# Top two of sixteen experts by sorted-eight operations, small operations moved off VectorE, and another order of the middle and the tail

### What does this kernel compute?

```python
h = layernorm(x) * (1 + ca) + sa
xc, z = split(h @ in_proj_w.T + in_proj_b)
xs = silu(causal_conv(xc)); A = -exp(clip(A_log, -5, 2))
Bm = xs @ B_w.T + B_b; Cm = xs @ C_w.T + C_b
dt = clip(softplus(xs @ dt_w.T + dt_b), 0.001, 0.2)
state = clip(state * exp(dt * A) + dt * B * x, -10, 10)     # a scan over t, for each of D x N
y = sum_n(C * state) * silu(z)
x = x + ga * (layernorm(y @ out_w.T + out_b + h) * ln_g + ln_beta)
h = layernorm(x) * (1 + cb) + sb
logits = h @ Wg; mask = top 2 of 16 (ties: the lower index)
gates = softmax(where(mask, logits, -inf))
y = sum_e gates[e] * ((silu(h @ W1[e] + b1[e]) * (h @ W11[e] + b11[e])) @ W2[e] + b2[e])
x = x + gb * (y + shared_expert(h))
```

### What was edited?

The gates: instead of copies, reductions and comparisons over 16 columns, VectorE takes the eight largest of each row of 16 logits in order (max) and their positions (max_index), reading PSUM directly, twice each for the two tiles of 128 positions, and builds the gates from the first two. The exponential is taken of the difference of the second and the first alone, in half 1 as a power on GpSimd. The small operations that prepare half 1 (clip, centre, kap, U) and the seeds of its groups are done on GpSimd, and ScalarE copies the seeds into place. The second norm of half 0 goes to ScalarE. The four first gate rows are loaded by one transfer. The low parts of the weights, but for two experts, are made on GpSimd in the tail. The order of the list changes in the middle, around the end of the scan, in the tail and at the end. Fewer warming matmuls are issued. The table of silu is loaded before the logits of half 1. The residual of the output projection is issued ahead of the last sums of the scan. The shared experts' sum is added to acc by VectorE after some experts of the tail, and the last expert is added straight to the result.

```diff
-DEDICATED, LOWS = 4, [0, 0, 0, 1, 3]
+DEDICATED, LOWS, LOW_FROM = 4, 2, 2
...
-        out += [("gate_t", 1)] * (x == NE + SHARED)
-        out += [("second", x)] + [("acc_from", 1)] * (x == NE + SHARED) + [("acc", x - 1)] * (x > NE + SHARED)
-        return out + [("lo", DEDICATED + LOWS[-1] + x - NE)] * (x - NE < NE - DEDICATED - LOWS[-1])
+        e = x - NE
+        out += [("gate_t", 1)] * (e == 4) + [("b2", 1)] * (e == 5)
+        out += [("second", x)] + [("acc", x - 1)] * (e > SHARED) + [("acc_shared", 1)] * (e == 7)
+        low = DEDICATED + LOWS + e - LOW_FROM
+        return out + [("lo", low)] * (DEDICATED + LOWS <= low < NE)
...
-                  7: [("sums", 1)], 8: [("mods", 0)], 9: [("guards", 0)], 10: [("bias", 0)], 12: [("brows", 0)],
-                  14: [("bias_low", 0)], 16: [("res", 0)]}.get(u, [])
+                  7: [("clip", 1)], 8: [("mods", 0), ("sums", 1)], 9: [("guards", 0), ("centre", 1)], 10: [("bias", 0), ("ratios", 1)], 11: [("u", 1)], 12: [("brows", 0)],
+                  14: [("bias_low", 0)], 16: [("res", 0)], 17: [("seeds", 0)]}.get(u, [])
...
-    first = [([], [("gate_y", 0), ("mid0", 0)]),
-             ([("warm", 6), ("mid1", 0)], [("mid2", 0), ("warm", 6)]),
-             ([("mid3", 0), ("logits", 0), ("h1", 0), ("h1", 1)], [("mid4", 0), ("mid4b", 0), ("act1", 0), ("act1", 1)]),
-             ([("mid5", 0), ("gate_t", 0)], [("h11", 0)] + q(0) + q(1) + h1(2) + h1(3) + [("gate_rows", 0)])]
+    first = [([("seeds", 1)], [("gate_y", 0), ("mid0", 0)]),
+             ([("warm", 6), ("mid1", 0)], [("mid2", 0), ("warm", 6), ("norm2", 0)]),
+             ([("mid3", 0), ("logits", 0), ("h1", 0)], [("mid4", 0), ("act1", 0)]),
+             ([("h11", 0), ("mid5", 0), ("gate_t", 0)], q(0) + h1(1) + [("gate_rows", 0)] + q(1) + h1(2) + h1(3))]
...
-            items += unit(u, weights + first[v][0], None, first[v][1], [("norm2", 0)] * (v == 2))
+            items += unit(u, weights + first[v][0], None, first[v][1])
...
-    items += [("prod", NU - 1)] + sums(NU) + [("gate_y", 1), ("res", 1)]
+    items += [("prod", NU - 1), ("res", 1)] + sums(NU) + [("gate_y", 1)]
     rest = [[("hid", y)] + [("h11", y + 1)] * (y + 1 < NE) + [("second", y)] for y in range(x, NE)]
-    mids = [[("mid0", 1), ("second", x - 1)], [("mid1", 1)], [("mid2", 1)], [("norm2", 1), ("mid3", 1)]]
-    for j, m in enumerate(mids):
-        items += m
-        if rest:
-            items += rest.pop(0)
-            if not rest:
-                items += [("warm", 6)]
-        if j < 3:
-            items += [("hi", e) for e in range(DEDICATED + 5 * j, min(DEDICATED + 5 * j + 5, NE))]
-        items += [("lo", e) for e in range(DEDICATED + LOWS[j], DEDICATED + LOWS[j + 1])]
-        if j == 3:
-            items += [("low_h2", 1)]
-    for r in rest:
-        items += r
+    groups = [("hi", e) for e in range(DEDICATED, NE)]
+    items += [("mid0", 1), ("second", x - 1)] + rest[0] + groups[:5] + [("mid1", 1)] + groups[5:10] + [("mid2", 1), ("warm1", 2)]
+    items += rest[1] + groups[10:] + [("norm2", 1)] + [("lo", DEDICATED + j) for j in range(LOWS)] + [("mid3", 1), ("low_h2", 1)]
     items += [("h1", NE), ("logits", 1), ("h1", NE + 1), ("h11", NE), ("h11", NE + 1), ("mid4", 1), ("act1", NE), ("act1", NE + 1)]
-    after = {NE: [("mid4b", 1)], NE + 1: [("mid5", 1), ("fin", 0)]}
+    after = {NE + 1: [("mid5", 1)], NE + 2: [("fin", 0)], NB * NE - 1: [("rest", 1), ("last", 1)]}
     for y in range(NE, NB * NE):
         items += second_half(y) + after.get(y, [])
-    items += [("acc", NB * NE - 1), ("fin", 1)]
     return items
...
-        GT_PS = [F[2], EB[1][:, 0:512]]
+        GT_PS = [F[1], EB[1][:, 0:512]]
...
+                elif what == "seeds":
+                    a, z = (0, FIRST[NG - 1]) if i == 0 else (FIRST[NG - 1], N)
+                    pool.wait_ge(s("saved"), NG - 1 + i)
+                    pool.wait_ge(s("r_ready"), 2)
+                    gp.tensor_tensor(SC[:, a:z], SC[:, a:z], R[1][:, a:z], ALU.mult).then_inc(s("seed_ready"), 1)
+                elif what == "clip":
+                    pool.wait_ge(s("dtl_ready"), i + 1)
+                    gp.tensor_scalar(blk(DT, i), blk(DT, i), 0.001, 0.2, ALU.max, ALU.min).then_inc(s("clipped"), 1)
+                elif what == "centre":
+                    m = CHUNK // 2 - 1
+                    pool.wait_ge(s("c0_ready"), 1)
+                    c, c0 = (blk(t, i).rearrange("p (k t) -> p k t", k=KC) for t in (CC, C0))
+                    gp.tensor_tensor(c, c0, c0[:, :, m:m + 1].broadcast_to([P, KC, CHUNK]), ALU.subtract).then_inc(s("c_ready"), 1)
+                    pool.wait_ge(s("c_ready"), i + 1)
+                    own(gp.tensor_tensor(kap[:, i * KC:i * KC + 1], CC[:, i * TB - 1:i * TB], c0[:, 0:1, m], ALU.add))
+                    own.wait()
+                    gp.tensor_tensor(kap[:, i * KC + 1:(i + 1) * KC], c[:, 0:KC - 1, CHUNK - 1], c0[:, 1:KC, m], ALU.add
+                                     ).then_inc(s("kap_ready"), 1)
+                elif what == "u":
+                    own(gp.tensor_scalar(blk(DT, i), blk(DT, i), -1.0 / LIMIT, None, ALU.mult))
+                    own.wait()
+                    gp.tensor_tensor(blk(U, i), blk(DT, i), blk(XS, i), ALU.mult).then_inc(s("u_ready"), 1)
...
+                elif what == "mid4" and i:
+                    pool.wait_ge(s("lgd_ready"), 2)
+                    gp.tensor_tensor(ex[:, :], euler[:, :], below[:, :], ALU.pow).then_inc(s("ex_ready"), 1)
                 elif what == "mid1":
                     inv_std(1 + 2 * i, BT)
                 elif what == "mid2":
                     inv_std(2 + 2 * i, BT)
-                elif what == "lo" and i < DEDICATED:
+                    if i == 0:
+                        own(gp.tensor_scalar(shift[:, :], mv[:, 0:2 * BT:2], -1.0, None, ALU.mult))
+                        own.wait()
+                        pool.wait_ge(s("rstd_ready"), 3)
+                        gp.tensor_tensor(shift[:, :], shift[:, :], rstd[:, 0:BT], ALU.mult).then_inc(s("shift_ready"), 1)
+                elif what == "lo" and not DEDICATED <= i < DEDICATED + LOWS:
                     pool.wait_ge(s("hi_ready"), i + 1)
+                    if i >= DEDICATED:
+                        pool.wait_ge(s("hid_done"), NE + i + 1 - DEDICATED - LOWS + LOW_FROM)
...
+            def shared_bias(b):
+                pe.wait_ge(s("gT_ready"), b + 1)
+                for j in range(BT):
+                    last = mm(YACC[b][:, j * D:(j + 1) * D], gT[b][:, j * P:(j + 1) * P], b2_sb[:, :], start=False,
+                              stop=b > 0 and j == BT - 1, skip_group_check=True)
+                last.then_inc(s("b2_ps"), 1)
+
             def second(x):
                 b, e = divmod(x, NE)
                 if e == 0:
                     for j in range(BT):
                         mm(YACC[b][:, j * D:(j + 1) * D], col(BS2).broadcast_to([P, P]), ident, start=b > 0 and j == 0,
                            stop=False, skip_group_check=True)
-                if e == SHARED:
-                    pe.wait_ge(s("gT_ready"), b + 1)
-                    for j in range(BT):
-                        last = mm(YACC[b][:, j * D:(j + 1) * D], gT[b][:, j * P:(j + 1) * P], b2_sb[:, :], start=False,
-                                  stop=b > 0 and j == BT - 1, skip_group_check=True)
-                    last.then_inc(s("b2_ps"), 1)
+                if e == SHARED and b == 0:
...
-                        for _ in range(4):
-                            mm(WARM_PS, ident, blk(hbT, 1), start=True, stop=True)
+                        for _ in range(2):
+                            mm(LG_PS[1][:, 0:TB], ident, blk(hbT, 1), start=True, stop=True)
...
+                    if i == 1:
+                        pe.wait_ge(s("gT_ready"), 1)
+                    elif 2 <= i < NE + 2:
                         pe.wait_ge(s("q_done"), min(i - 1, NE))
                     elif i >= 2:
                         pe.wait_ge(s("a1_ready"), i - 1)
                     first_layer(h1_bank(i), i, 0).then_inc(s("h1_ps"), 1)
                 elif what == "h11":
                     if i == 0:
-                        pe.wait_ge(s("gT_ready"), 1)
+                        pe.wait_ge(s("lg_read"), BT)
                     elif i <= NE:
                         pe.wait_ge(s("hid_done"), i)
                     else:
                         if i == NE + 1:
-                            pe.wait_ge(s("lg_read"), NB)
+                            pe.wait_ge(s("lg_read"), BT * NB)
...
+                    if b and k == 0:
+                        act.wait_ge(s("seed_ready"), 1 if step < STEPS - 1 else 2)
+                        last = nc.scalar.copy(segs(eb(i), n)[:, :, 0], SC[:, n0:n0 + n])
...
-                elif what == "mid4":
-                    act.wait_ge(s("lgd_ready"), i + 1)
-                    A(ex[:, :], rp[:, :], ACT.Exp).then_inc(s("ex_ready"), 1)
-                    if i:
```

(157 more changed lines are left out.)

35 lines of the change are left out of this document (18 added, 17 removed).

### What does the profiler show before the change?

One profiled execution on the slowest core, in us unless ns is written; L12 is line 12 of the kernel. 1 busy time (PEld: TensorE's weight loads), 2 busy tenths in 40 slices (PEclk: granted clock), 3 DMA queues, 4 the chain that ended last, 5 costly groups with the idle time before them and its releaser, 6 DMA issues.

```text
span 252.3 us, 3883 instructions; the slowest of 8 cores (247.7 to 252.3 us)
## 1 busy us (share of the span) xinstructions
PE 185.3 (73%) x1142; PEld 164.7 (65%) x1142; DVE 207.0 (82%) x403; ACT 154.2 (61%) x432; POOL 118.8 (47%) x129
## 2 busy tenths in 40 slices
PE   0781044555454499849989899998979986999993
PEld 0541044444444388738978788886869985999993
DVE  2467699999999989997799999999975558788664
ACT  2368799977787494651869686685709463233330
POOL 5100768569995641801786596969771100000000
PEclk9997555557775755976999999999997999999998
DMA  6208994699999998000433513220000000000000
GB/s 144 93 10 152 228 290 174 63 304 291 321 229 279 289 373 311 13 3 7 148 115 97 200 28 107 78 44 21 1 3 0 0 3 21 0 3 1 0 3 21
DMA packets 11636, 28.17 MB, mean 112 GB/s; under 512 B 3392, under 2 KB 6368, under 8 KB 11616
## 3 DMA queue, kind: packets, MB, share of 16 engines
q1 hardware_dynamic: 10576, 26.92, 37.5%
q10 hardware_dynamic: 1040, 1.01, 1.4%
HBM read 27.52 MB, written 0.41 MB: 111 GB/s over the span
## 4 chain that ended last, share of the span: by engine, by line
PE 30%; DVE 26%; DMA 15%; issue 13%; POOL 10%; ACT 4%; DVEq 0%; ACTq 0%; POOLq 0%; SPq 0%
DVE e L965 11%; DMA Bt<-bc_rows 7%; PE y_sum L603 5%; DMA Ct<-bc_rows 4%; POOL Bt L452 4%; PE f L579 4%; PE y_sum L551 3%; PE e L603 3%; POOL Ct L463 3%; DVE DD L959 2%; DMA wmod_sb<-in_wmod 2%; PE f L568 2%; PE f L573 2%; PE f L569 2%; POOL S L496 2%
## 5 line engine op out<-in xcount | busy, mean ns | idle before, releaser
L551 PE MATMUL y_sum<-Ct,y_order 128*128 128x128 f32 (+1 forms) x280 | 50.7, 344 | 42.5 <-DVE Ct L975 42.5
L551 PEld LDWEIGHTS y_sum<-Ct,y_order 128*128 128x128 f32 x280 | 47.4, 251 | 46.8 <-DVE Ct L975 32.1
L751 ACT ACTIVATE e<-CC,absA 128x128 f32<-128x128 f32 x217 | 65.6, 354 | 19.4 <-DVE Ct L975 16.2
L965 DVE TENSOR_TENSOR_SCAN e<-DD,e 128x774 f32<-128x774 f32 (+1 forms) x34 | 63.6, 1871 | 0.3
L463 POOL TENSOR_TENSOR Ct<-Ct,IV 128x384 f32<-128x384 f32 (+1 forms) x40 | 42.0, 1052 | 24.2 <-ACT IV L762 23.2
L452 POOL TENSOR_TENSOR Bt<-Bt,U 128x384 f32<-128x384 f32 (+1 forms) x39 | 41.0, 1053 | 18.5 <-DMA Bt<-bc_rows 18.5
L579 PE MATMUL f<-h2T,WE 128*128 128x256 f32 x144 | 39.0, 395 | 0.0
L819 ACT ACTIVATE S<-f,WE 128x256 f32<-128x256 f32 x36 | 15.0, 471 | 25.3 <-PE f L573 25.3
L762 ACT ACTIVATE IV<-CC,negA 128x256 f32<-128x256 f32 x64 | 28.9, 496 | 0.5 <-ACT gT L798 0.5
L603 PE MATMUL y_sum<-WE,HID 128*128 128x128 f32 x208 | 28.4, 281 | 0.2 <-DVE HID L1062 0.2
L579 PEld LDWEIGHTS f<-h2T,WE 128*128 128x128 f32 x144 | 25.8, 200 | 2.3
(11 more groups left out here) (190 smaller groups left out, 303.6 us busy)
## 6 DMA issues: line engine op xcount, KB each, us to landing
WE<-in_wexp SPq DMA_DIRECT2D x18, 386.0 KB, 15.8
Bt<-bc_rows SPq DMA_DIRECT2D x6, 768.0 KB, 8.5
Ct<-bc_rows SPq DMA_DIRECT2D x6, 768.0 KB, 12.0
Bt<-bc_rows SPq DMA_DIRECT2D x4, 896.0 KB, 13.9
Ct<-bc_rows SPq DMA_DIRECT2D x4, 896.0 KB, 14.6
GR<-gate_rows SPq DMA_DIRECT2D x12, 128.0 KB, 3.2
GR<-gate_rows ACTq DMA_DIRECT2D x4, 128.0 KB, 3.0
cs<-in_consts SPq DMA_DIRECT2D x1, 336.0 KB, 4.3
```

Source lines behind the costliest of these rows:

```text
L551: last = mm(YSA[:, cols], y_order[:, :], Ct[step % CRING][:, j * TB + cols.start:j * TB + cols.stop], start=first and j == 0, stop=False, ...
L751: last = A(eb(i)[:, j * SEG + 1:(j + 1) * SEG].rearrange("p (t w) -> p t w", w=2), c, ACT.Exp, scale=absA[:, n0 + j:n0 + j + 1])
L965: own(V.tensor_tensor_scan(e, DD[i % 2][:, 0:n * SEG], e, 0.0, ALU.subtract, ALU.min))
```

### What were the times without the change?

| | us |
|---|---|
| median of 3 | 253.5 |
| lowest to highest | 253.47 to 254.33 |
| the profiled execution | 254.23 |
| its span, slowest core (all cores 247.7 to 252.3) | 252.3 |
| busy: TensorE matmul / VectorE / ScalarE / GpSimd | 185.3 / 207.0 / 154.2 / 118.8 |

### What did the forecast say?

VectorE was taken to bound the scan and TensorE the tail; terms of 1.4 + 0.8 + 2.0 + 1.7 + 1.0 + 4.7 gave 11.6 us, less 3 for GpSimd, so 245 us, 240 to 250 in 8 of 10 cases.

### What happened to the run time?

New time over old: 0.9555, so faster.

| | before | after |
|---|---|---|
| median of four, us | 253.61 | 242.89 |
| lowest to highest | 253.47 to 254.33 | 241.57 to 245.28 |
| ratio, with its 95% interval | 1 | 0.9555 (0.9507 to 0.9603) |
| span of the eight cores in the profiled execution | 247.7 to 252.3 | 238.1 to 243.5 |

The kernel is 10.7 us faster; 245 was forecast, 240 to 250. This is the page of the profile after: busy time and share, the 40 slices and the granted clock.

A forecast was written before the change was run, and what follows sets the result against it.

The forecast's parts named there:

- The router: Middle: its run falls from 3.3 us plus 0.75 behind it to 2.4, saving 1.7; tail: TensorE's router and gate waits, 1.3.
- The seeds: Scan of half 1: five operations with their starts leave VectorE, 0.8 us.
- The norm: Middle: the normalisation leaves VectorE, 1.97 us for two operations there, counted as 2.0 us.
- The order around the gates: Middle: first layers no longer behind the gates, one broadcast for four; 1.0 of VectorE's 3.5 us wait saved.
- The preparation of half 1: First half: VectorE loses clip, centring, U and two kap operations, about 1.4 us; GpSimd takes them late enough.
- The tail's chain: Tail: three savings of 1.0 us each, from the output residual, a late HID, and the table load with exponential.
- residual: Tail: the output residual leaves the chain, 1.0 us.
- late HID: Tail: the HID at 194.15 that holds up X2 no longer does so, 1.0 us.
- table load: Tail: table load and exponential ahead of the HID at 204.89, which waited 2.54 us; 1.0 us saved.
- The ending: End of the tail: 0.4 us saved.
- The 3 us taken off for GpSimd: Whole kernel: GpSimd, with four more kinds of work, holds back some of the 11.6 us; 3 us deducted.
- The strongest way to the other side: GpSimd's small operations delay Bt and Ct in the scan, fewer warming matmuls lower TensorE's tail clock; 256 us, no separate chance.

### Why was the prediction right in its time and wrong in its terms?

The main cause of the 10.7 us is the router, the choice of the top two experts and their gates: about 5.6 of them. With the old top two alone put back into the changed kernel it took 248.6 us instead of 242.9 (ratio to the kernel before 0.9776, 0.9737 to 0.9816, against 0.9555, 0.9507 to 0.9603). The next is the seeds, the small products that start a group of states in half 1: with them alone back on VectorE it took 245.9 us (0.9697, 0.9644 to 0.9750). Over the eight cores the mean gain is 9.1 us; 4.6 of it come back with the old router and 2.5 with the seeds, and about 2 are left for the tail, the preparation of half 1 and all else, which were not undone alone.

**What bounds the kernel.** The prediction had VectorE as the bound of the scan and TensorE's waits as all that can be won in the tail. Right: after the change VectorE was still busy 38.99 of 40.10 us in the late scan, and TensorE 30.00 of 30.00 us in the middle of the tail.

**The router was forecast at 1.7 us in the middle and a share of 1.3 in the tail, and brought 5.6.** Here the prediction was most off. It counted VectorE's own operations, 14 + 4 before and eleven after. Those came out about right: they are 1.4 us shorter, and undoing them delayed the gates of half 0 by 1.95 us. Beyond them it missed in two places.
First, it put nothing for the clock of TensorE in the middle, where TensorE waits for the gates too. With the old router in the changed kernel it stood idle for 2.95 us ahead of the gates' transpose and 0.98 more behind it, with the new one for 0.94 and 0.64 (core 2 and core 0). On six of eight cores the clock was then down, to 0.57 from 110 to 114 us on one of them, the lower level, 1.2 GHz, for about six sevenths of that window. The four matmul records of a first layer then take 1.92 us instead of 1.03, and the activated first layers (S) that hang on them come late. From the gates to the end of the scan the two cores with a full clock took 71.6 us, the others 72.7 to 73.6, and the changed kernel 71.3. With five idle matmuls added in the wait the kernel with the old router fell into the same groups: 71.6 us on the three cores at full clock, 72.7 on the four whose clock fell, and 73.5 on one that the added matmuls held up. Before the change all eight cores had a lowered clock from 2 to 6 us behind the gates, 0.50 to 0.69, and none has after it. The Trainium skill, "TensorE: Matmul & The Clock Gate", Part 1, has the same two levels, 1.2 and 2.4 GHz, and lets an idle TensorE drop to the lower one; the traces agree in this: behind waits of 2.95 us the clock was down, on all five cores that had them.
Second, its 1.3 us for the waits of TensorE in the tail were too few. There eleven small operations of the router stood between the first and the second HID (the product of an expert's two first layers) of the tail. The two HID were 3.86 us apart before (204.89 and 208.75), with a low part of a weight (0.68 us) between them as well, and are 0.80 apart now (193.29 and 194.09). With the old router alone put back they were 3.25 us apart, and the way from the first HID to the end was 44.75 us instead of 42.89 on cores with a full clock: 1.9 us.

**The seeds were forecast at 0.8 us and brought 2 to 3.6.** They were counted by their shortest form, 0.16 us, although two of the five took 0.57 to 0.59 and 1.14 to 1.16 us on every core of the trace before. With the seeds put back, two of the four between the gates and the end of the scan took 0.59 and 1.13 us, and they ended only when GpSimd's running instruction ended (150.31 beside 150.28, and 167.60 beside 167.57). With a full clock that stretch was 2.05 us longer with them, which is the sum of the four durations; two cores at half clock ahead of the gates took 75.46 us, and the time was 3.0 us longer by the medians and 3.6 by the ratios. The Trainium skill, "SBUF — State Buffer", section "Who interferes with whom", says that a VectorE instruction with both inputs in SBUF contends with a GpSimd instruction that reads SBUF; the traces agree, as the seeds of the other chunks, with one input in PSUM, took 0.14 to 0.18 us in all kernels and on all cores.

**The norm was forecast at 2.0 us and brought nothing.** A duration on VectorE, 1.97 us, was taken for time on the path. The path there is X2, norm, transpose, logits. With the norm off VectorE, the engine reached its next scan earlier and then waited 2.00 us for the logits. ScalarE takes 0.88 us for the norm, and GpSimd makes the shift first. With the norm put back on VectorE the gates came 0.5 us earlier on every core, and the time stayed within the noise. The 1.97 us were no fixed price either: in the tail, where GpSimd was idle, the same two operations took 0.60.

**The order around the gates was forecast at 1.0 us and brought none that can be shown.** With the old order back, cores with a full clock took 71.11 us from the gates to the end of the scan, with the new one 71.31. With only the rows' transfer issued late, GpSimd's first gate product began 2.9 us later, and the stretch stayed at 71.30. With the old order two cores of eight fell in clock behind the gates and took 72.79 us; whether the new order guards against that is open after one profiled execution of each. The single transfer in place of four was not undone. The prediction read the waits behind the gates as a matter of order; by the cores on either side of it, most of them were a matter of the clock.

**The preparation of half 1 was forecast at 1.4 us, and 0.4 is seen from the first scan to yg** (70.5 and 70.1 us, with 2 us of scatter between the cores before and 1 us after; this part was not undone alone). In the six kernels of the experiments, all with the new preparation, the mean is 69.4 to 70.1 us, so the gain may be up to 1.1. The operations, 1.4 us, are gone from VectorE. In the trace of core 0 the scan that makes C, which stayed there, now takes 1.32 us where it took 0.69, beside GpSimd's products, and VectorE waits 0.44 us for a Bt that stands behind GpSimd's centring and 0.33 us for the Ct behind it.

**The tail's chain was forecast at 3.0 us (residual, late HID, table load) and brought 1.2**: from yg to the first HID 14.0 and 12.8 us on cores with a full clock. The residual brought none there, since yg to the statistics is 1.23 us before and after (core 4): it ran beside yg already. It cost only on the five cores before whose clock was low there, 1.8 us instead of 1.23. The late HID brought about its 1.0: from yg to X2 3.88 us and 3.11, from there to X2n 2.80 and 2.43. The table load of 1.28 us was moved, not hidden. It left the way from h2L (the low part of h2T) to HID, which fell from 4.80 to 2.95 us, and now lies, with 0.5 us of casts, ahead of h2H (the high part): from X2n to h2L 2.53 us became 4.33. In the profiled execution four of eight cores took 14.4 to 14.7 us for this chain, their clock falling behind TensorE's wait of 1.70 us for h2H, which the four others had too. With the old order around the gates, and with the gate rows issued late, no core did. The prediction warned of a lower clock in the tail through fewer warming matmuls; a lower clock is there, but before the change five cores had it in this chain too, and whether the warming matmuls have a part in it was not tested.

**The ending was forecast at 0.4 us and brought 0.3**: from the last HID of the tail to VectorE's last instruction 3.79 us and 3.48.

**The 3 us taken off for GpSimd** were not lost as such. In the late scan VectorE waits for GpSimd once, 0.4 us, and at the preparation twice, 0.44 and 0.33 us. The sum before that deduction was 11.6 us and the measured gain 10.7. That these agree, and that the forecast of 245 us had 242.9 in its range, is luck, as errors cancel: about 5 us too little for router and seeds, about 6 too much for norm, preparation, order and the tail's chain. The strongest way to the other side, 256 us by GpSimd ahead of its Bt and Ct products, did not come.

### What carries over to other kernels?

Price an operation by who waits for it, not by how long it keeps its engine: the serial run of the router, for which two engines wait in both halves, was worth 5.6 us where the gates of half 0 came 1.95 us earlier, and a 2 us operation beside the path was worth nothing. When an engine's wait becomes shorter, look at the granted clock behind it on each core; cores of one execution that fell on different sides of the clock are an experiment for free, if one looks at how each came into the stretch. Before moving a small operation off VectorE, look whether its duration ends with an instruction of GpSimd: then it is worth more than its short form says, and putting one input in PSUM may do as well, which was not tried.

### What did the runs show of the hardware that I had not expected?

- The clock's effect comes in steps: in the kernel with the old router and warming matmuls the way from the gates to the end of the scan was 71.64 to 71.65 us on three cores, 72.70 to 72.72 on four and 73.52 on one.
- Of the cores that came to the gates of half 0 at full clock, none of 25 fell where TensorE's two waits around the gates' transpose were at most 0.94 and 0.65 us; two of eight fell with waits of 1.00 and 1.03 (the old order), four of seven with 0.80 and 0.98 (old router, five matmuls added), and all five with 2.95 and 0.78 to 0.98 (old router).
- Five matmuls that nobody reads, issued in the wait, went with a full clock throughout on three cores of eight, where without them no core had it. Where the clock was at half already they ran on beyond the gates and made it worse, 73.52 us instead of 71.65.
- Small operations of VectorE on two inputs in SBUF that begin beside one of GpSimd end with it: 0.59 and 1.13 us for 128x6, and 0.93 us for the 128x2 difference in the new router, which took 0.16 in the tail, where GpSimd was idle. The norm's two operations from SBUF to SBUF, with one large input, took 1.97 us beside GpSimd's products and 0.60 in the tail.
- MAX8 on 16 columns takes 0.27 us for two tiles straight from PSUM, and FIND_INDEX8 0.17 us each: a top two with ties settled for 1.5 us beside GpSimd and 0.77 in the tail, where copies, reductions and comparisons took 3.3 in the middle. Making the gates from it takes 1.2 us where it took 0.8.
